# A vision tower on one Trainium2 core: the second experts' stage normalises in its own block, counts ranks with triangular products, matches in bf16 and keeps deeper row buffers; part of the last state-space products comes earlier, and a quantised feed-forward stage is reordered

## The diff under test

**Feed-forward of layer 0.** ACT runs one tiny silu at the stage's start. PE turns only group 0 before the units, groups 1 and 2 behind units 4 and 5; ACT and DVE take the second half of the quantising and the splits of groups 1 and 2 inside the first units; the scaling of `w2` moves from behind unit 0 to before the first tap. At the end the adds of tiles 4 to 7 alternate with the rounding of the last three tiles, and the spread of their scales comes one tile sooner on PE.

**State space.** Tiles 7 to 10 are projected in two steps: channel blocks 0 and 1 inside the last unit (states 4 to 7), blocks 2 and 3 after the last eviction.

**Experts.** The normalisation stands inside the block of `capacity_experts`, with `fresh` semaphores; the router products follow PE's transposes directly. Ranks: one product with a matrix of ones gives totals per tile, one with a strict upper triangle the counts inside a tile; DVE scans over 352 columns, adds, multiplies and reduces. Token numbers are split in two parts (number / 32 and remainder) so that table products run in bf16, and put together again after the turn. Six row buffers, four output buffers (so four spare row blocks in `m_ys`), six weight buffers instead of eight; the second result is read back into a tile of its own. POOL clears four output buffers instead of two, ahead of the normalisation's powers, and its loop is scatter of `e`, then fetch of `e + 6`.

```diff
             for i, (g, c) in enumerate(UNITS):
                 project(i)
+                if i in (4, 5):
+                    turn(i - 3)
...
+            act.wait_ge(s["ones"], 1)
+            nc.scalar.activation(first[:, :], ones[:, 0:2], ACT.Silu)
...
-            act.wait_ge(s["half"], 2)
-            weighed(*HALVES[1])
-            high(1)
-            high(2)
+            nc.scalar.activation(w2[:, :], w2[:, :], ACT.Copy, scale=wscale[:, 1:2]).then_inc(s["w2s"], 1)
...
+                if i == 1:
+                    act.wait_ge(s["half"], 2)
+                    weighed(*HALVES[1])
+                if i in (2, 3):
+                    high(i - 1)
...
+                if i == 0:
+                    rounded(*HALVES[1])
+                if i in (3, 4):
+                    low(i - 2)
...
+            add(4)
+            scaled(FIRST)
+            add(5)
+            scaled(FIRST + 1)
+            whole(FIRST)
...
+                        if u == len(units) - 1 and 4 <= n < 4 + NT - done[t]:
+                            project(t, done[t] + n - 4, 0, HC)
                 for n in range(done[NCH - 1], NT):
-                    project(NCH - 1, n)
+                    project(NCH - 1, n, HC)
...
-    RB, XB, LEAD = len(w), 4, 4
+    RB, XB, YB, LEAD = len(w), 6, 4, 4
...
+            for dst, src in loads:
+                sp.dma_start(dst, src).then_inc(s["mt_in"], 16)
+            for e in range(LEAD):
+                weights(e)
+            sp.wait_ge(nm["x_dve"], NT - len(ACT_TILES))
+            sp.wait_ge(nm["x_act"], len(ACT_TILES))
...
             for e in range(E):
+                scatter(e)
                 if e + XB < E:
                     fetch(e + XB)
-                scatter(e)
...
+            norm_turn(nc, pe, nm, x, ident, lambda g, k: turned[KC * g + k])
+            pe.wait_ge(s["mt_in"], 16 * len(loads))
...
+            nc.tensor.matmul(total, lower[:, 1, :], every, start=True, stop=True).then_inc(s["mt_total"], 1)
+            nc.tensor.matmul(within, lower[:, 0, :], every, start=True, stop=True).then_inc(s["mt_within"], 1)
...
+            link(nc.vector.tensor_tensor_scan(every, reset[:, :], total, 0.0, ALU.mult, ALU.add))
+            dve.wait_ge(s["mt_within"], 1)
+            link(nc.vector.tensor_tensor(every, every, within, ALU.add))
+            link(nc.vector.tensor_tensor(every, every, hot[:, :, :, :].rearrange("p k e t -> p (k e t)"), ALU.mult))
+            for k in range(2):
+                last = nc.vector.tensor_reduce(rank[:, k, :], cum[:, k, :, :].rearrange("p e t -> p t e"), X, ALU.add)
...
-    E, RB = 16, 8
+    E, RB = 16, 6
```

More of the change, by code:

```diff
@@ L1233, in _, with low @@
             ternary(w1, w1q, "w1q")
[L1234 to L1235 removed]
+            def low(g):
+                lo, hi = GROUPS[g]
                 for k in range(KC):
@@ L1263, in _ @@
             scales(NS - 1)
[L1264 to L1274, removed]
+            add(4)
[3 more added lines that the diff above has]
+            whole(FIRST)
+            add(6)
+            scaled(FIRST + 2)
+            clipped(FIRST)
+            whole(FIRST + 1)
+            add(7)
+            clipped(FIRST + 1)
+            whole(FIRST + 2)
+            clipped(FIRST + 2)
+            for n in range(8, NT):
                 add(n)
@@ L2810, in pool_dma_sems, with capacity_experts @@
     return made
-def capacity_experts(nc, d, x, xT, layer, tables, w, w_in, w_dram, h, ident):
+def capacity_experts(nc, d, x, xT, layer, tables, w, w_dram, h, ident, loads):
     E, F, J = 16, 2, 3
@@ L2838, in capacity_experts @@
         g = pool_dma_sems(nc, stack, " ".join(f"me_x{b}" for b in range(XB)) + " "
-                          + "me_out0 me_out1")
+                          + " ".join(f"me_out{b}" for b in range(YB)))
+        nm = {k: s[f"mn_{k}"] for k in NORM_SEMS.split()}
+        w_in = [s[f"m_w_in{b}"] for b in range(RB)]
+        small = norm_small(sb, "mn")
         logits = sb("mt_logits", [TT, NT, E])
@@ L2845, in capacity_experts @@
         pick = sb("mt_pick", [TT, NT, 2])
[L2846 to L2853, removed]
+        hot = sb("mt_hotb", [TT, 2, E, NT])
+        ids = sb("mt_idsb", [TT, NT, 2, 2 * E], BF16)
+        cum = sb("mt_cumb", [TT, 2, E, NT])
+        rank = sb("mt_rankb", [TT, 2, NT])
+        ranks16 = sb("mt_ranks16", [TT, CAP], BF16)
+        match = sb("mt_matchb", [TT, 2 * NT, CAP], BF16)
+        table = sb("mt_tableb", [2 * E, CW])
+        found = sb("mt_foundb", [P, J, E])
         rows = sb("mt_rowsb", [P, J, E], U32)
@@ L2871, in capacity_experts @@
         po = ps("me_po", [P, 2 * BANK])
-        turned = [pu[0][:, 0, :], pu[0][:, 1, :], pu[1][:, 0, :]]
+        turned = [pt[:, 0, :], pt[:, 1, :], pu[0][:, 0, :], pu[0][:, 1, :], pu[1][:, 0, :], pu[1][:, 1, :]]
+        total, within = (pu[0][0:TT, k, 0:2 * E * NT] for k in range(2))
         block = stack.enter_context(nc.Block())
@@ L3075, in _ @@
         def _(dve):
-            link = chain(dve, s["mt_v"])
+            link = chain(dve, s["mt_v"], -1)
             wide = [TT, NT, E]
-            nc.vector.memset(one[:, :], 1.0)
-            link(nc.vector.memset(rows[96:P, :, :], 0))
-            dve.wait_ge(s["mt_logit_mm"], 2)
+            norm_dve(nc, dve, nm, link, h, x, small, 1e-5, True)
+            for n, (a, b) in enumerate(GROUPS):
+                dve.wait_ge(nm["turned"], KC * n + 1)
+                nc.vector.tensor_copy(xT[:, 0, a * TT:b * TT], turned[KC * n][:, 0:(b - a) * TT]).then_inc(nm["xt_dve"], 1)
+            nc.vector.memset(rows[96:P, :, :], 0)
+            dve.wait_ge(s["mt_in"], 16 * len(loads))
+            nc.vector.tensor_copy(ranks16[:, :], ranks[:, :]).then_inc(s["mt_rank16"], 1)
+            dve.wait_ge(s["mt_logit_mm"], 1)
             link(nc.vector.tensor_tensor(logits[:, :, :], po[0:TT, 0:NT * E].rearrange("p (t n) -> p t n", n=E),
```

235 lines of the change are left out of this document (121 added, 114 removed).

## The program it belongs to

```python
# layer 0, feed-forward: both products with rounded activations and ternary weights
def act_quant(x):                       # per token
    scale = 127.0 / jnp.clip(jnp.max(jnp.abs(x), axis=-1, keepdims=True), 1e-5)
    return jnp.clip(jnp.round(x * scale), -128, 127) / scale
h = bit_linear(layernorm(h), w1)        # 256 -> 1024
h = silu(depthwise_conv1d(h, conv_w, conv_b))   # three taps along the tokens of an image
return bit_linear(h, w2)                # 1024 -> 256
...
# layer 2, attention, the end
y = (selective_scan(...) + u * D) * silu(res)   # 512 channels
return y @ W_out                        # 512 -> 256
...
# layer 2, feed-forward: 16 experts, the best 2 of each token, at most `capacity` tokens per choice
probs = softmax(layernorm(h) @ router_w);  w, idx = lax.top_k(probs, 2)
oh = one_hot(idx, 16);  rank = cumsum(oh, axis=0) - oh      # place of a token in its expert's queue
keep = sum(rank * oh) < capacity                            # capacity 185
dispatch[e, slot] = token                                   # table of token numbers
xe = x_pad[dispatch]                                        # rows gathered per expert
out = einsum(silu(xe @ gate_w) * (xe @ up_w), down_w) * wbuf
combined = zeros.at[dispatch].add(out)                      # rows scattered back
```

## Baseline

| what | value |
|---|---|
| time, median of 3 runs (lowest to highest) | 1907.51 us (1906.76 to 1907.86) |
| the profiled execution: time, span | 1912.56 us, 1910.7 us |
| share of the span: PE, DVE, ACT, POOL busy | 78%, 73%, 44%, 33% |
| feed-forward of layer 0 | 190.9 to 309.1 us |
| the part of the state-space stage with `c_*` tiles | 668.9 to 931.2 us |
| experts of layer 2 | 931.2 to 1159.0 us |

### Its profile

The page is one execution under the profiler, slowest core; times in us unless marked ns, Lnnn a source line. Parts: engine busy times, 40 slices in busy tenths (PEclk is TensorE's granted clock), DMA queues, the critical chain, the costliest instruction groups (busy, mean ns, idle before and its releaser), DMA issues. The chain is left out here.

```text
span 1910.7 us, 23908 instructions
## 1 busy us (share of the span) xinstructions
PE 1482.1 (78%) x8469; PEld 1178.2 (62%) x8469; DVE 1391.9 (73%) x2364; ACT 837.9 (44%) x1624; POOL 624.1 (33%) x435
## 2 busy tenths in 40 slices
PE   3899456399999766877649865975879799879797
PEld 3586345399996333444529864963368689566697
DVE  7576897996766599999456646968984577676676
ACT  5466652465554755554115434741243333423332
POOL 1500000322200099999226752355031230100320
PEclk8988578699999878889859987988989989869899
DMA  4410101110001304130355322003513010310110
GB/s 100 106 35 2 45 1 53 51 45 11 34 1 42 143 1 140 42 99 0 108 186 147 106 86 58 23 13 79 168 28 99 26 36 7 90 22 1 43 34 26
DMA packets 65158, 111.52 MB, mean 58 GB/s; under 512 B 32427, under 2 KB 43603, under 8 KB 63427
## 3 DMA queue, kind: packets, MB, share of 16 engines
q1 hardware_dynamic: 57316, 90.69, 16.4%
q0 software_dynamic: 4848, 13.04, 2.8%
q10 hardware_dynamic: 2876, 6.25, 1.2%
HBM read 83.85 MB, written 20.88 MB: 55 GB/s over the span
## 5 line engine op out<-in xcount | busy, mean ns | idle before, releaser
L2725 PE MATMUL c_pc<-c_st,ident 128*128 128x407 f32 x384 | 160.4, 568 | 50.0 <-POOL c_st L2689 43.8
L2681 POOL TENSOR_TENSOR c_dbub<-s_dub,s_bcb 128x814 f32<-128x814 f32 x96 | 171.2, 1810 | 80.4 <-POOLq L47 70.7
L2664 ACT ACTIVATE c_da<-s_deltab,s_ab 128x407 f32<-128x407 f32 x192 | 108.1, 594 | 115.6 <-DVE c_st L2769 96.2
L2725 PEld LDWEIGHTS c_pc<-c_st,ident 128*128 128x128 f32 x384 | 78.4, 211 | 129.9 <-POOL c_st L2689 60.1
L2765 DVE TENSOR_TENSOR_SCAN c_da<-c_da,c_dbub 128x814 f32<-128x814 f32 x60 | 110.6, 1843 | 2.5 <-ACT c_da L2668 2.5
L2183 ACT ACTIVATE e_sg<-e_pu,e_b 128x444 f32<-128x444 f32 (+1 forms) x96 | 56.7, 590 | 80.3 <-PE e_pu L2109 74.8
L2264 DVE TENSOR_TENSOR e_sg<-e_sg,e_gate 128x444 f32<-128x444 f32 (+1 forms) x96 | 54.7, 570 | 48.1 <-ACT e_sg L2183 45.1
L3478 DVE SCALAR_TENSOR_TENSOR dc_acc<-dc_pp,dc_cw,dc_acc 128x1311 f32<-128x1311 f32 x48 | 75.8, 1584 | 19.1 <-ACT dc_acc L3395 17.8
L2071 POOL TENSOR_TENSOR e_wlb<-e_wb,e_whb 128x1024 fp32r<-128x1024 f32 x16 | 42.1, 2656 | 126.1 <-ACT e_whb L2158 126.1
L2963 POOL DMA_INDIRECT me_xe<-m_xs,mt_rowsb x48 | 56.2, 1171 | 51.2 <-DVE mt_rowsb L3129 36.9
L3696 POOL TENSOR_TENSOR do_msb<-do_msb,d_half 111x8 f32<-111x8 f32 x11 | 27.7, 2519 | 137.9 <-DVE do_msb L3957 137.9
(11 more groups left out here) (699 smaller groups left out, 4696.7 us busy)
## 6 DMA issues: line engine op xcount, KB each, us to landing
s_bcb<-s_bc SPq DMA_DIRECT2D x48, 407.0 KB, 3.8
m_wb<-in_m_w SPq DMA_DIRECT2D x16, 768.0 KB, 7.8
e_wb<-in_e_w SPq DMA_DIRECT2D x4, 2048.0 KB, 7.7
d_z<-d_first ACTq DMA_DIRECT2D x11, 384.0 KB, 2.7
d_first<-d_z SPq DMA_DIRECT2D x11, 384.0 KB, 3.6
le_wb<-in_l_w_e SPq DMA_DIRECT2D x9, 384.0 KB, 3.0
de_wb<-in_d_w_e SPq DMA_DIRECT2D x8, 384.0 KB, 3.1
m_ys<-me_yb SPq DMA_DIRECT2D x1, 2688.0 KB
```

The lines of the kernel that those rows point to most:

```text
L2664: last = nc.scalar.activation(da[k % 2][:, c * CH:(c + 1) * CH], delta[:, t, c0 + c, :], ACT.Exp, scale=a[:, n, c0 + c:c0 + c + 1])
L2681: nc.gpsimd.tensor_tensor(wide(dbu[k % DB][:, :]), du[:, t, c0:c0 + HC, :], bc[n][:, 0:1, :].broadcast_to([P, HC, CH]), ALU.mult).then_inc ...
L2725: last = nc.tensor.matmul(pc[:, c, 0:CH], ident[:, :], st[k % YB][:, c * CH:(c + 1) * CH], start=False, stop=(n == N - 1), skip_group_chec ...
```

## Measured

New time over old: 0.9838, so faster.

The changed kernel takes 1877.00 us (median of 4 runs, 1875.63 to 1878.46), the kernel before 1907.68 us beside it: a ratio of 0.9838 with a 95% interval from 0.9820 to 0.9856. The forecast was 1873 with a range from 1863 to 1885; 30.7 us are saved where 34.7 were forecast.

What follows compares the result with a forecast made beforehand. Bounds: a serial engine chain up to the row numbers, then POOL's gather and scatter issues. 3.5 + 1.2 + 8.4 + 6.6 + 4.9 - 0.6 + 8.6 + 0 + 2.1 = 34.7 us; 1912.56 - 34.7 - 5.05 gives 1873, range 1863 to 1885.

Steps and rivals of the forecast that it cites:

- Scan end: State-space stage's tail on PE: 16 of 32 output-product records leave, the moved ones covered by waits; 3.5 us saved, ends 0 and 3.6.
- Stage entry: Start of the experts' stage: DVE's idle time before its first work falls from 3.01 to 1.78; 1.2 us saved, ends 0 and 1.8.
- Logits: Experts' front: second barrier goes (4.4 us), router products run at the high clock (4.2); 8.4 us saved, low end 4.2.
- the products run at 1.2 GHz: Rival for the router products: 4.2 us less saved, 1877.0; shares a 0.10 chance with a first gather awaiting the zero fill.
- Ranks: Experts' front, PE products and DVE scan: 11.5 us becomes 4.85; 6.6 us saved, ends 4.6 and 7.5.
- Match and table: Experts' front: bf16 halves PE's table products, DVE's 22 comparisons set the pace at 5.04 us; 4.9 saved, ends 0 and 6.
- Row numbers: End of the experts' front: two more small DVE operations and a taller turn; 0.6 us lost, ends 0.4 and 1.0.
- Expert loop: POOL's loop: one scatter group and one gather group fewer ahead of the last gathers; 8.6 us saved, ends 0 and 9.4.
- a sign of being wrong: Expert loop: a last turn on PE that still waits for rows was listed as showing the forecast wrong.
- Long issues: POOL's loop: issues long by 1.07 us come from DVE's subtraction me_wl; about 15, as many after as before.
- Feed-forward of layer 0: First stage: 0 at the front, as new waits replace 5.3 us; at the tail roundings fill half of 4.2, 2.1 saved.
- The sum: All terms over the three changed stages: 34.7 us saved, from 1912.56 to 1877.9 for the profiled execution.

Runs made afterwards that it cites:

- the best version: Changed kernel with router products awaiting only the router's two loads, token numbers written along memory, result copy behind the second product; 1870.35 us, ratio 0.9796 to the kernel before.

## Review

### Why the prediction was right

*Scan end.* 3.5 forecast, 3.45 measured.

*Stage entry.* 1.2 forecast, 3.01 - 1.32 = 1.7.

*Logits.* 8.4 forecast; 956.10 - 934.17 = 21.9 became 937.01 - 919.68 = 17.3, so 4.6. This is the term that failed, and it is the 3.8 us that the front lacks. Two steps were wrong: that the small tables' loads are hidden, as the products waited 2.04 us for the last of them, and that the products keep the clock of the transposes, as it fell from 1.00 to 0.50 within them. The run with the router's own loads shows that the clock can fall without the wait; why it falls stays open. The rival "the products run at 1.2 GHz" was the nearer one, and half right. In the best version, with no wait and the clock at 1.00, the logits come 13.1 us behind the stage's start: 8.8 saved, near the forecast.

*Ranks.* 6.6 forecast; 11.5 became 949.16 - 943.24 = 5.9, so 5.6. The missing 1.0 is `mt_idsb`, which the forecast hid behind PE and which the strided bf16 write made 3.30 us long; the run that writes along memory gives it back.

*Match and table.* 4.9 forecast; 10.3 became 4.43, so 5.9. DVE sets the pace as forecast, but its 22 comparisons take 4.01 us, not 5.04. The estimate of 4.0 that was worked out from the Trainium skill ("VectorE: DVE Perf Modes", the perf-mode tier table) agrees.

*Row numbers.* 0.6 lost forecast; 1.40 became 955.47 - 953.59 = 1.9, 0.5 lost.

*Expert loop.* 8.6 forecast, 150.7 - 141.1 = 9.6 measured, 0.2 over the upper end. The mechanism is shown by the run with the old buffers. The last turn of rows stands at 130.67 us before, 130.68 in that run and 122.65 after, so the buffers moved it by 8.0. The other 1.6 are not theirs: from that turn to the last copy it is 18.5 us after and 18.4 with the old buffers, and 20.1 in the profile of before. The last turn still waits 1.80 us for rows. The prediction names that as a sign of being wrong, but its own sum needs it: as long as less than its 9.4 is saved, POOL holds the end. That the result buffers belong to the gain was not in the working. The 9.4 is no hard end, as turns took 6.43 and 6.68 us behind the last gathers.

*Long issues.* As many as before, 13 where the prediction estimated 15. The doubled subtraction ties them to `me_wl`. The Trainium skill ("SBUF — State Buffer", SBUF: two separate sides) says that a DVE operation with two SBUF inputs and a GpSimd operation that reads SBUF exclude each other. The trace agrees on the side of POOL, whose issue reads row numbers from SBUF: 2.04 us beside 0.97.

*Feed-forward of layer 0.* 2.1 forecast, 3.86 in this pair of profiles and 1.7 to 2.9 in the one with this change alone. The wait before the additions fell from 4.2 to 0.9 us. Before the taps it fell from 5.3 to 3.5, but before the low parts it rose from 1.5 to 2.9, so the front gave about nothing, as forecast.

*The sum* is 34.7 us in the three stages, as forecast, with 3.8 too few in the logits and 1.0 in the ranks, and about as much more in the first stage, the match, the loop and the scan stage. That these cancel is luck. The row numbers came 15.4 us closer to the stage's start, not 21 to 22. The 4 us between 1873 and 1877 are not tied to a step of the change. The 95% interval of the ratio is 27.5 to 34.3 us saved, and the nine unchanged stages together take between 1293.5 and 1307.9 us in the fourteen profiles, 1301.4 and 1299.2 in the two kernels' own.

### What to carry to other kernels

Before a barrier is called the cost, look at what else arrives there: with the barrier gone the last of nine small loads, then a falling clock were next. In a loop in which one engine issues both gathers and scatters, look at what stands ahead of the last gather. More row buffers moved it here, and the result buffers had to let the scatters fall behind. Of gains in a long chain, count each to the next engine that is ready late: this front gained 15.4 us, the best version 5.2 more up to the row numbers, and the zero fill let 3.6 of those through to the first gather.

### What was not expected of the hardware

- A bf16 result written across memory costs DVE 1.65 us for 352 columns, f32 across memory 0.68, bf16 along memory 0.73.
- The granted clock fell from 0.99 to 0.50 within products that followed the transposes without a pause in one kernel, and stayed at 1.00 in another with the same front. It was 0.79 near the loop's end in one kernel and 1.00 in another with the same loop.
- A small load issued at 923.21, ahead of four loads of 0.79 MB, let PE begin at 930.43, 7.2 us later.
- Stages of equal code differ between profiles by up to 5.7 us (attention of layer 0, 135.4 to 141.1) and 6.7 us (the stage behind the experts, 349.3 to 356.0).
